# Masks first, late weights held back, one row of data in two halves, and a new order of steps: attention and a mixture-of-experts block on eight cores

## The chip, the cores and the metric

One Trainium2 chip, eight cores, each with the same program on two of the sixteen sequences. A core has TensorE (PE, with its weight loads shown as PEld), VectorE (DVE), ScalarE (ACT), GpSimd (POOL) and SyncE (SP); SP and ACT issue the DMAs here, each on a queue of its own (q1 and q10 in the profile), and both queues are served by the core's 16 DMA engines. The metric is the device time of the slowest core in microseconds; the number that counts is the median of a kernel's runs.

## The reference, cut to what matters

```python
x = x + xattn(layernorm(x), ctx, query_mask, kv_mask)      # 16 query heads, 4 key heads, width 16, rotary embedding
x = x + ffn(layernorm(x))                                  # the block below; B, T, D = 16, 256, 256

scores = where(kv_mask & query_mask, Q @ K.T * scale, finfo.min)
out = softmax(scores) @ V ; out = out @ w_out

x1 = x + silu(pw_w @ causal_conv3(x) + pw_b)
rw = top-2 softmax of (x1 @ router_w + router_b), spread over 8 experts
combined = sum_e rw[e] * silu(x1 @ expert_w[e] + expert_b[e])
h = rmsnorm(x1 + combined @ out_w + out_b)
return h + (gelu(h @ down + b) @ up + b)
```

Both masks are inputs. A row of the query mask multiplies the scale of the queries, and a key mask becomes a penalty column of the keys, so the first score needs both.

## The kernel before, in words

A core has two sequences of 256 tokens, cut into four tiles of 128 tokens (tiles 0 and 1 are the first sequence). For each tile: centre the tokens, turn them, project the queries (`q_proj`), apply the rotary table (`rope_q_part`), split the result into a high part (`q_first` on ACT) and a rest (`q_rest` on POOL), turn the heads (`q_turn`) and pack them (`q_pack` on ACT). Keys go the same way once for each sequence (`kv`, `rope_k_part`, `k_first`, `k_rest`, `k_turn`, `k_pack0`, `k_pack1`). Then come eight `scores` matmuls for a tile, of which DVE takes row maxima (`maxima`); the negated maxima (`negate`) are turned, copied and written by a small DMA into spare rows of the queries (`max_rows`); 8 chunks of transposed scores (`scores_T`) follow, each exponentiated on ACT (`exp_chunk`), then `values`, the output projection, the second norm, the convolution, the router, four chunks of two experts for each tile (`experts` on PE, `expert_silu` on ACT, `mix` on DVE), and the tail of each tile (`mix_turn`, `mix_out`, `h_turn`, `down`, `up`, `store`).

The expert weights are loaded in fp32 (2 MB) and split by the kernel into a high part (`experts_first` on ACT, four pieces, each waiting for the whole load) and a rest (`experts_rest` on POOL, eight pieces).

What sets the order: every engine runs its own in-order program. A table `AT` gives each step of each tile a beat, and for each beat an engine goes through its steps in a fixed sequence of `due(...)` loops (DVE from line 969, ACT from line 701, POOL from line 537, PE from line 1268). A beat is not a time: what comes later in an engine's program waits behind what stands before it, and a step waits on semaphores for its data. So a step that waits for a load holds everything that stands behind it on its engine. The masks are such a step: `masks` (DVE, line 777) waits for the key mask and for the small query mask `tok_m8` (0.5 KB, four bytes in each of 128 partitions).

On SP's queue stand, in this order, the two inputs and contexts, then `w_late` (840 KB), `w_experts` (2048 KB), `w_up` and three small ones (lines 406 to 415). On ACT's queue stand `w_kv`, `w_q`, the two rotary tables, the key mask (128 copies of 512 bytes) and `tok_m8` (lines 575 to 581). Five `keep_warm` groups of small matmuls on a zero tile stand in PE's program, and 18 at its start.

Of the kernel before, what the change touches and what calls it, by code (L numbers as in the profile page):

```python
# [51 lines left out]
WARM = (3, 3, 5, 5, 17)  # L52
# [6 lines left out]
for _name, _size in W_SIZES:  # L59
# [4 lines left out]
EARLY, LATE, UP_AT, EXPERTS_AT = W_AT["q"][1], W_AT["down"][1], W_AT["up"][0], W_AT["experts"][0]  # L64
# [52 lines left out]
    "h_first": (207, 218, 227, 232),
    "gelu": (222, 223, 231, 234),
    "late_first": (45,),
    "experts_first": (35, 37, 39, 43),  # L120
    "ln1_stats": (10, 15, 26, 32),
    "centre": (14, 31, 33, 45),
    "masks": (11,),
    "ln1_scales": (22, 67),
    "key_column": (16,),
    "rope_k_part": (18, 53),
    "k_rest": (25, 63),
    "k_pack1": (28, 29, 65, 74),
# [5 lines left out]
    "normalise": (87, 112, 133, 166),
    "add_stats": (93, 123, 145, 174),
    "apply_norm": (108, 128, 149, 179),
    "conv": (114, 135, 163, 185),
    "silu_residual": (121, 143, 172, 196),
    "u_rest": (127, 147, 177, 201),
    "top_two": (126, 148, 182, 203),  # L140
    "mix": (138, 140, 150, 155, 159, 167, 170, 179, 189, 191, 193, 198, 208, 210, 213, 217),
    "mix_rest": (178, 195, 216, 222),
    "scale_h": (202, 204, 223, 229),
    "result": (224, 230, 231, 234),
    "scale_norm_w": (70,),
    "keep_warm": (11, 17, 39, 41, 55),
    "key_turn": (13,),
    "x_turn": (16, 32, 40, 49),
    "kv": (14, 43),
    "q_proj": (18, 35, 51, 69),  # L150
    "k_turn": (20, 27, 64, 72),
    "q_turn": (28, 30, 45, 47, 75, 78, 80, 81),
# [1222 lines left out]
```

## Time and profile before

| | us |
|---|---|
| median of 3 runs (lowest, highest) | 146.62 (145.56, 147.5) |
| the profiled execution's own time | 147.9 |
| its span on the slowest core, core 2 | 146.1 |
| spans of the eight cores | 140.3 to 146.1 |
| busy on core 2: PE, DVE, ACT, POOL | 111.4, 87.7, 70.6, 40.3 |

The profile follows one execution on its slowest core. The span runs from the first to the last instruction; the execution's own time is 1.8 us longer than the span, and 1.3 us above the median of the runs. Lines `L...` are lines of the kernel before. In the page's view of 40 slices of 3.65 us each, the DMA engines are busy in the first six slices and all but idle afterwards, DVE shows nothing in slices 3 to 6, and from slice 9 on PE is busy nine tenths or more in nearly every one. The chain of work that ended last can be followed back only to 127.97 us there, so the start is read from waits and from the timeline.

### The profile page before, as it was taken

How to read it: one execution, taken by the hardware profiler on the slowest of the kernel's cores; microseconds unless marked ns; L12 is line 12 of the kernel's file. 1: busy time of each engine (PE TensorE's matmuls, PEld its weight loads, DVE VectorE, ACT ScalarE, POOL GpSimd, SP SyncE). 2: the span in 40 equal slices, each digit the busy share in tenths (PEclk: the TensorE clock that was granted, in tenths of full speed). 3: DMA queues.
4: the chain of work that ended last, by engine and by line, in shares of the span. 5: the costliest groups of instructions: out<-in, count | busy, mean ns of one | idle time of the engine just before them, and what ended most of it. 6: DMA issues, size and time to landing. Idle time of an engine off the chain costs nothing. (4 is left out here: it accounts for less than half of the span.)

```text
span 146.1 us, 1933 instructions; the slowest of 8 cores (140.3 to 146.1 us)
## 1 busy us (share of the span) xinstructions
PE 111.4 (76%) x615; PEld 82.9 (57%) x615; DVE 87.7 (60%) x203; ACT 70.6 (48%) x141; POOL 40.3 (28%) x84
## 2 busy tenths in 40 slices
PE   7400140859697499989999996499999999998992
PEld 4200130558366375566465785367678889987851
DVE  6600005678999976988976625272377768758241
ACT  0420000238680187747577798945364364344830
POOL 7500204213699501200200150033000250570440
PEclk9955555557999968999999999975899999999997
DMA  4999880000000000000000000000000000000022
GB/s 136 210 240 168 245 288 13 0 0 0 9 4 0 4 0 0 2 4 4 4 0 4 4 2 0 0 0 0 0 2 0 4 0 0 0 2 4 0 72 72
DMA packets 3258, 5.48 MB, mean 38 GB/s; under 512 B 1264, under 2 KB 2352, under 8 KB 3120
## 3 DMA queue, kind: packets, MB, share of 16 engines
q1 hardware_dynamic: 2240, 4.77, 12.0%
q10 hardware_dynamic: 1008, 0.59, 2.5%
q8 instruction: 5, 0.08, 0.2%
q14 instruction: 5, 0.04, 0.1%
HBM read 4.74 MB, written 0.52 MB: 36 GB/s over the span
## 5 line engine op out<-in xcount | busy, mean ns | idle before, releaser
L855 DVE TENSOR_REDUCE mx<-bank 128x2 f32<-128x512 f32 x32 | 21.2, 687 | 1.9 <-PE bank L1130 1.6
L645 ACT ACTIVATE probs<-bank 128x512 f32<-128x512 f32 x32 | 18.0, 595 | 6.4 <-PE bank L1151 5.6
L942 DVE SCALAR_TENSOR_TENSOR raw<-raw,rw 128x256 f32<-128x256 f32 x28 | 13.9, 497 | 9.5 <-ACT raw L683 8.4
L1130 PE MATMUL bank<-kz,q_pair 128*128 128x512 f32 x32 | 14.6, 476 | 4.3 <-DVE mx L855 4.2
L1024 PE MATMUL bank<-w_hi,q_tok 128*128 128x512 f32 (+1 forms) x40 | 16.9, 422 | 0.6 <-DVE q_tok L896 0.6
L1151 PE MATMUL bank<-q_pair,kz 128*128 128x256 f32 x64 | 13.8, 326 | 3.4 <-ACT probs L645 3.3
L683 ACT ACTIVATE raw<-bank 128x512 f32<-128x512 f32 x16 | 9.6, 598 | 13.9 <-PE bank L1030 9.8
L1025 PE MATMUL bank<-w_lo,q_tok 128*128 128x512 f32 (+1 forms) x40 | 15.8, 396 | 0.0
L1026 PE MATMUL bank<-w_hi,q_tok 128*128 128x512 f32 (+1 forms) x40 | 15.8, 395 | 0.0
L444 POOL TENSOR_SCALAR rstd<-mv 128x1 f32<-128x1 f32 (+1 forms) x6 | 1.6, 269 | 50.2 <-DVE mv L886 46.0
L1151 PEld LDWEIGHTS bank<-q_pair,kz 128*128 128x128 f32 x64 | 10.4, 203 | 7.8 <-ACT probs L645 7.2
L1030 PE MATMUL bank<-bias_rows,ones_b 128*128 128x512 f32 (+3 forms) x28 | 10.9, 389 | 0.0
L780 DVE TENSOR_REDUCE any_key<-key_m 128x2 f32<-128x512 uint8 x1 | 0.7, 686 | 16.4 <-DMA tok_m<-in_qmask_tok 16.4
L1130 PEld LDWEIGHTS bank<-kz,q_pair 128*128 128x128 f32 x32 | 6.1, 193 | 7.6 <-DVE mx L855 5.8
L573 ACT ACTIVATE xT<-bank 128x256 f32<-128x256 f32 x4 | 1.5, 377 | 18.1 <-PE bank L1035 18.1
L501 POOL TENSOR_TENSOR w_lo<-raw,w_hi 128x512 fp32r<-128x512 f32 x8 | 10.0, 1277 | 0.2 <-ACT w_hi L573 0.2
L1118 PE MATMUL bank<-unit,probs 128*128 128x1 bf16 x4 | 0.2, 165 | 12.3 <-POOL probs L475 12.3
L1024 PEld LDWEIGHTS bank<-w_hi,q_tok 128*128 128x128 f32 x40 | 8.1, 204 | 2.2 <-issue 1.1
L1111 PE MATMUL bank<-warm 128*128 128x256 bf16 x51 | 8.3, 325 | 1.1 <-POOL warm L448 1.1
L1164 PE MATMUL bank<-probs,v_aug 128*32 128x512 f32 x64 | 8.9, 630 | 0.2 <-ACT probs L645 0.2
L1026 PEld LDWEIGHTS bank<-w_hi,q_tok 128*128 128x128 f32 x40 | 8.1, 203 | 1.7
L1025 PEld LDWEIGHTS bank<-w_lo,q_tok 128*128 128x128 f32 x40 | 8.1, 203 | 1.1
(130 smaller groups left out, 231.7 us busy)
## 6 DMA issues: line engine op xcount, KB each, us to landing
raw<-in_w_experts SPq DMA_DIRECT2D x1, 2048.0 KB, 19.9
raw<-in_w_late SPq DMA_DIRECT2D x1, 840.0 KB, 13.4
x<-in_x_tok SPq DMA_DIRECT2D x2, 256.0 KB, 4.8
ctx_T<-in_ctx_T SPq DMA_DIRECT2D x2, 256.0 KB, 6.5
out_y<-probs SPq DMA_DIRECT2D x4, 128.0 KB, 1.7
raw<-in_w_q ACTq DMA_DIRECT2D x1, 256.0 KB, 6.0
w_kv<-in_w_kv ACTq DMA_DIRECT2D x1, 128.0 KB, 3.1
norm_w<-in_norm_w SPq DMA_DIRECT2D x1, 128.0 KB, 16.5
```

What stands on the lines that cost most here:

```text
L501: g.tensor_tensor(wx_part(w_lo, c, WX_RESTS), wx_part(raw, c, WX_RESTS), wx_part(w_hi, c, WX_RESTS).bitcast(F32), ALU.subtract).then_inc(S ...
L645: s_.activation(probs[:, kt, grp], ST_BANK[m % 2], ACT.Exp).then_inc(S["exp_ready"], 1)
L683: s_.activation(flat(ys[n % 4]), EX_BANK[n % 4], ACT.Silu).then_inc(S["ys_ready"], 1)
L855: v.tensor_reduce(mx[:, i].rearrange("p (a y) -> p a y", a=2)[:, :, c], S_BANK[n % 2].rearrange("p (a n) -> p a n", a=2), axis=AX.X, op=AL ...
L942: v.scalar_tensor_tensor(acc[i], ys[n % 4][:, k], weight, acc[i], ALU.mult, ALU.add).then_inc(S["comb_step"], 1)
L1024: t.matmul(dst, l_hi, r_hi, start=start, stop=False)
L1025: t.matmul(dst, l_hi, r_lo, start=False, stop=False)
L1026: return t.matmul(dst, l_lo, r_hi, start=False, stop=stop)
L1030: return t.matmul(dst, ones_b[0:rows, :], bias_rows[0:rows, at:at + n], start=False, stop=True)
L1130: t.matmul(S_BANK[n % 2], q_pair[:, s, c, q * P:(q + 1) * P], keys_of(s, c % NG), start=True, stop=True).then_inc(S["s_mm"], 1)
L1151: last = t.matmul(ST_BANK[m % 2][:, half * T:(half + 1) * T], kz[:, s, K_SLOTS[grp][half], kt * P:(kt + 1) * P], q_pair[:, s, grp::NG, q * ...
L1164: last = t.matmul(PV_BANK[32 * grp:32 * grp + 32], v_aug[:, s, kt, grp], probs[:, kt, grp], start=(kt == 0), stop=(kt == NT - 1))
```

## The change

Four things. On SP, the first input is loaded as two halves of 128 KB with the first context between them, each half with a semaphore of its own, and SP then waits until the key mask, the query mask and `w_q` have landed before it issues the late weights and all that follows on its queue. On ACT's queue both masks are issued first, then `w_kv`, `rope_k`, `w_q`, `rope_q`. The statistics of tile 0 wait for the first half alone. And all beats of `AT` are new, with seven `keep_warm` groups in place of five.

```diff
-WARM = (3, 3, 5, 5, 17)
+WARM = (3, 3, 23, 8, 2, 4, 1)
...
-    "masks": (11,),
+    "masks": (21,),
...
         @block.sync
         def _(sp):
-            sp.dma_start(x[:, 0], a["x_tok"][0]).then_inc(S["x_in0"], 16)
+            sp.dma_start(x[:, 0, 0], a["x_tok"][0][:, 0]).then_inc(S["x_in00"], 16)
             sp.dma_start(ctx_T[:, 0], a["ctx_T"][0]).then_inc(S["ctx_in0"], 16)
+            sp.dma_start(x[:, 0, 1], a["x_tok"][0][:, 1]).then_inc(S["x_in0"], 16)
             sp.dma_start(x[:, 1], a["x_tok"][1]).then_inc(S["x_in1"], 16)
             sp.dma_start(ctx_T[:, 1], a["ctx_T"][1]).then_inc(S["ctx_in1"], 16)
+            sp.wait_ge(S["key_in"], 16)
+            sp.wait_ge(S["tok_in"], 16)
+            sp.wait_ge(S["w_q_in"], 16)
             sp.dma_start(raw[:, EARLY:LATE], a["w_late"]).then_inc(S["w_late_in"], 16)
             sp.dma_start(raw[:, EXPERTS_AT:], a["w_experts"]).then_inc(S["wx_in"], 16)
...
-            act.dma_start(w_kv[:, 0:2].rearrange("p a k n -> p (a k n)"), a["w_kv"]).then_inc(S["w_kv_in"], 16)
-            act.dma_start(raw[:, 0:EARLY], a["w_q"]).then_inc(S["w_q_in"], 16)
-            act.dma_start(rope_q, a["rope_q"]).then_inc(S["rope_q_in"], 16)
-            act.dma_start(rope_k, a["rope_k"]).then_inc(S["rope_k_in"], 16)
             act.dma_start(key_m8.rearrange("p b t -> p (b t)"),
                           a["key_mask"].rearrange("b t -> (b t)").partition_broadcast(P)).then_inc(S["key_in"], 16)
             act.dma_start(tok_m8, a["qmask_tok"]).then_inc(S["tok_in"], 16)
+            act.dma_start(w_kv[:, 0:2].rearrange("p a k n -> p (a k n)"), a["w_kv"]).then_inc(S["w_kv_in"], 16)
+            act.dma_start(rope_k, a["rope_k"]).then_inc(S["rope_k_in"], 16)
+            act.dma_start(raw[:, 0:EARLY], a["w_q"]).then_inc(S["w_q_in"], 16)
+            act.dma_start(rope_q, a["rope_q"]).then_inc(S["rope_q_in"], 16)
...
             def ln1_stats(i):
                 s, q = seq(i)
-                dve.wait_ge(S[f"x_in{s}"], 16)
+                dve.wait_ge(S["x_in00"], 16)
+                if i > 0:
+                    dve.wait_ge(S[f"x_in{s}"], 16)
```

VectorE, from the end of its first statistics, before: `any_key`, `tok_m` and `alive` are the step `masks`, `xc` is the centring of tile 0.

```order
L755 BN_STATS st<-x 128x6
L758 BN_AGGR mv<-st 128x2
L780 TENSOR_REDUCE any_key<-key_m 128x2
L781 CAST tok_m<-tok_m 128x4
L782 TENSOR_TENSOR alive<-tok_m,any_key 128x4
L764 TENSOR_SCALAR xc<-x,mv 128x256
```

And with the change:

```order
L770 TENSOR_SCALAR xc<-x,mv 128x256
L761 BN_STATS st<-x 128x6
L764 BN_AGGR mv<-st 128x2
L809 TENSOR_TENSOR rk<-bank,rope_k 128x128 x2
L815 COPY v_aug<-bank 128x8x16
L820 TENSOR_TENSOR kf<-rk 128x64 x2
L825 COPY kf<-kf 128x2x16
L786 TENSOR_REDUCE any_key<-key_m 128x2
L787 CAST tok_m<-tok_m 128x4
```

The centring of tile 0 stood behind the masks; now it and the rotary step of the first keys stand ahead of them.

ScalarE, from the first packed keys (`kz`) to the first exponentials, before: `w_hi` is a piece of the expert weights (the one of 512 columns belongs to the late weights), `q_pair` is `q_pack`, `q_tok` is `q_first`.

```order
L573 ACTIVATE kz<-bank 64x4x128 x2
L573 ACTIVATE q_pair<-bank 128x4x128 x2
L573 ACTIVATE xT<-bank 128x256
L573 ACTIVATE w_hi<-raw 128x1024 x3
L573 ACTIVATE q_tok<-qf 128x64x8
```

And with the change:

```order
L577 ACTIVATE kz<-bank 64x4x128 x2
L577 ACTIVATE xT<-bank 128x256
L577 ACTIVATE q_tok<-qf 128x64x8
L577 ACTIVATE w_hi<-raw 128x1024
L577 ACTIVATE q_pair<-bank 128x4x128 x2
L577 ACTIVATE q_tok<-qf 128x64x8
L577 ACTIVATE xT<-bank 128x256 x2
L577 ACTIVATE w_hi<-raw 128x1024 x2
L577 ACTIVATE w_hi<-raw 128x512
L577 ACTIVATE k_tok<-kf 128x20x16
L577 ACTIVATE q_pair<-bank 128x4x128 x2
```

The first piece of the expert weights, which waits for the whole load, stood behind the first two packed queries; now it stands ahead of them.

ScalarE again, around the first two expert chunks (`raw` is `expert_silu`, `probs` is `exp_chunk`), before:

```order
L683 ACT_TABLE_LOAD
L683 ACTIVATE raw<-bank 128x512
L660 ACTIVATE z<-bank 128x2x128
L663 ACTIVATE mid<-bank,columns 128x128 x2
L645 ACT_TABLE_LOAD
L645 ACTIVATE probs<-bank 128x512 x2
L573 ACTIVATE mid<-bank 128x256
L683 ACT_TABLE_LOAD
L683 ACTIVATE raw<-bank 128x512
L645 ACT_TABLE_LOAD
L645 ACTIVATE probs<-bank 128x512
```

And with the change:

```order
L687 ACT_TABLE_LOAD
L687 ACTIVATE raw<-bank 128x512
L577 ACTIVATE mid<-bank 128x256
L649 ACT_TABLE_LOAD
L649 ACTIVATE probs<-bank 128x512 x2
L687 ACT_TABLE_LOAD
L687 ACTIVATE raw<-bank 128x512
L577 ACTIVATE mid<-bank 128x512
```

The second expert chunk stood ahead of the last exponentials, which then needed their table once more; now it stands behind all of them, and two of the five table loads between the first exponential and the last expert chunk are gone.

## Rows read from the trace of the kernel before

**Rows 1.** Waits of the whole span: us in total, times, longest.

```profile
DVE any_key L780 <- DMA tok_m<-in_qmask_tok: 16.4, 1, 16.4
...
PE bank L1151 <- ACT probs L645: 3.3, 2, 2.1
```

**Rows 2.** Timeline of VectorE: start, us, what.

```profile
25.24 0.35 DVE L764 TENSOR_SCALAR xc<-x,mv 128x256 f32<-128x256 f32 x1 [0.18 <-DVE alive L782]
...
44.79 1.19 DVE L865 SCALAR_TENSOR_TENSOR neg_max<-mx,neg_max 128x16 fp32r<-128x16 f32 x1
```

**Rows 3.** DMA issues: size, us from issue to landing.

```profile
raw<-in_w_experts SPq DMA_DIRECT2D x1, 2048.0 KB, 19.9
raw<-in_w_late SPq DMA_DIRECT2D x1, 840.0 KB, 13.4
...
tok_m<-in_qmask_tok ACTq DMA_DIRECT2D x1, 0.5 KB, 20.1
```

**Rows 4.** Timeline of SP's queue: issue of the expert weights.

```profile
3.04 0.43 SPq L411 DMA_DIRECT2D raw<-in_w_experts  x1
```

**Rows 5.** Windows while loading; the last columns are PE clock, DMA share, GB/s.

```profile
1.00:9.00 8.00, 4.03 (x21) 2.77 (x21) 4.71 (x6) 2.74 (x4) 4.19 (x7) 0.92 0.91 228
9.00:16.00 7.00, 0.00 (x0) 0.00 (x0) 0.00 (x0) 0.00 (x0) 0.00 (x0) 0.50 0.91 166
16.00:22.20 6.20, 2.29 (x12) 1.97 (x12) 0.00 (x0) 0.00 (x0) 0.96 (x2) 0.50 0.89 279
```

**Rows 6.** Windows by stage: length, busy PE, PEld, DVE, ACT, POOL, clock.

```profile
34.64:51.09 16.45, 12.13 (x73) 8.79 (x72) 15.66 (x25) 8.25 (x15) 13.32 (x14) 0.99 0.02 4
51.09:97.10 46.01, 40.77 (x246) 27.57 (x245) 31.42 (x75) 34.99 (x66) 4.94 (x13) 0.96 0.01 2
97.10:143.98 46.88, 45.20 (x241) 36.17 (x241) 27.28 (x72) 21.29 (x52) 13.26 (x37) 0.93 0.03 9
```

**Rows 7.** Timeline of ScalarE, around the first packed queries.

```profile
33.75 0.60 ACT L573 ACTIVATE q_pair<-bank 128x512 fp32r<-128x512 f32 x1 [0.20 <-PE bank L1105]
...
35.36 2.95 ACT L573 ACTIVATE w_hi<-raw 128x1024 fp32r<-128x1024 f32 x3
```

**Rows 8.** Timeline of TensorE: the first scores, a group of warming matmuls.

```profile
34.64 1.11 PE L1130 MATMUL bank<-kz,q_pair 128*128 128x512 f32 x2
...
46.24 2.02 PE L1111 MATMUL bank<-warm 128*128 128x256 bf16 x17
```

**Rows 9.** Groups by line, VectorE, 34.64 to 51.09: busy us, mean ns.

```profile
L814 DVE TENSOR_TENSOR kf<-rk 128x64 f32<-128x64 f32 x2 | 2.0, 1028 | 0.0
L764 DVE TENSOR_SCALAR xc<-x,mv 128x256 f32<-128x256 f32 x2 | 1.6, 779 | 0.0
L847 DVE TENSOR_TENSOR qf<-rq 128x256 f32<-128x256 f32 x1 | 1.5, 1543 | 0.0
...
L819 DVE COPY kf<-kf 128x32 f32<-128x32 f32 x1 | 1.1, 1142 | 0.0
...
L803 DVE TENSOR_TENSOR rk<-bank,rope_k 128x128 f32<-128x128 f32 x2 | 0.5, 276 | 0.0
...
L809 DVE COPY v_aug<-bank 128x128 f32<-128x128 f32 x1 | 0.3, 275 | 0.0
```

**Rows 10.** The same view of VectorE, 25 to 35.4.

```profile
L832 DVE CAST kz<-bank 64x512 fp32r<-64x512 f32 x2 | 1.4, 694 | 0.8 <-PE bank L1082 0.8
...
L847 DVE TENSOR_TENSOR qf<-rq 128x256 f32<-128x256 f32 x1 | 0.4, 424 | 0.0
L814 DVE TENSOR_TENSOR kf<-rk 128x64 f32<-128x64 f32 x2 | 0.4, 218 | 0.0
```

**Rows 11.** Groups by line, ScalarE, 51.09 to 97.1: table loads.

```profile
L683 ACT ACT_TABLE_LOAD x2 | 2.6, 1283 | 0.0
L645 ACT ACT_TABLE_LOAD x2 | 2.6, 1283 | 0.0
```

**Rows 12.** Windows with the columns of Rows 6: first core 1, then core 2.

```profile
96.00:104.00 8.00, 8.00 (x43) 5.62 (x42) 4.89 (x14) 5.13 (x9) 1.30 (x5) 1.00 0.00 1
...
96.00:104.00 8.00, 8.00 (x30) 6.13 (x23) 3.24 (x11) 3.27 (x6) 2.49 (x9) 0.57 0.00 0
```

More of the change, by code:

```diff
@@ L134 @@
[L134 to L145, printed above, removed]
@@ L146 @@
-    "keep_warm": (11, 17, 39, 41, 55),
-    "key_turn": (13,),
[L148 to L152, printed above, removed]
+    "late_rest": (62,),
+    "experts_rest": (36, 39, 44, 46, 49, 52, 55, 57),
+    "root2": (110, 125, 155, 188),
+    "route_gap": (131, 147, 192, 211),
+    "routing": (145, 160, 195, 212),
+    "root3": (207, 209, 232, 235),
+    "residual": (215, 217, 237, 238),
@@ new lines @@
+    "ident_first": (7,),
+    "wq_permute": (12, 12),
+    "x_first": (17, 30, 40, 41),
+    "k_first": (21, 47),
+    "q_first": (31, 39, 57, 68),
+    "k_pack0": (27, 29, 53, 59),
+    "q_pack": (36, 37, 48, 49, 65, 70, 80, 84),
+    "max_rows": (67, 85, 102, 122),
+    "exp_chunk": (
+        74, 75, 77, 78, 81, 86, 88, 89, 90, 95, 96, 97, 99, 103, 106, 107, 108, 111, 114, 115, 120, 121,
+        127, 128, 129, 133, 135, 138, 141, 142, 149, 153),
+    "o_copy": (93, 112, 136, 158),
+    "on_first": (105, 119, 148, 179),
@@ new lines @@
+    "z_taps": (116, 131, 168, 192),
+    "gate_tanh": (126, 140, 178, 203),
+    "u_first": (137, 143, 179, 203),
+    "route_tanh": (144, 159, 195, 212),
+    "expert_silu": (144, 154, 160, 164, 165, 171, 172, 182, 183, 188, 195, 199, 212, 214, 219, 221),
+    "mix_first": (197, 198, 225, 229),
+    "square": (207, 208, 231, 234),
+    "h_first": (217, 218, 237, 239),
+    "gelu": (226, 230, 240, 241),
+    "late_first": (46,),
+    "experts_first": (34, 42, 44, 51),
+    "ln1_stats": (10, 11, 13, 16),
@@ new lines @@
+    "centre": (15, 26, 27, 31),
+    "masks": (21,),
+    "ln1_scales": (27, 32),
+    "key_column": (24,),
+    "rope_k_part": (17, 44),
+    "k_rest": (23, 49),
+    "k_pack1": (32, 34, 57, 59),
+    "rope_q_part": (28, 35, 54, 65),
+    "maxima": (
+        39, 40, 41, 47, 50, 51, 53, 60, 68, 70, 71, 73, 76, 77, 79, 80, 86, 87, 89, 90, 92, 95, 96, 98, 102,
+        103, 105, 106, 110, 112, 114, 117),
+    "negate": (62, 82, 99, 119),
+    "normalise": (100, 116, 143, 175),
+    "add_stats": (108, 123, 153, 186),
@@ new lines @@
+    "apply_norm": (113, 129, 157, 190),
+    "conv": (120, 133, 170, 194),
+    "silu_residual": (127, 141, 179, 204),
+    "u_rest": (138, 144, 182, 208),
+    "top_two": (131, 146, 192, 211),
+    "mix": (148, 158, 160, 164, 168, 173, 177, 183, 199, 201, 206, 209, 215, 217, 221, 224),
+    "mix_rest": (198, 198, 227, 230),
+    "scale_h": (212, 213, 234, 237),
+    "result": (235, 238, 239, 243),
+    "scale_norm_w": (43,),
+    "keep_warm": (11, 17, 20, 29, 36, 55, 67),
+    "key_turn": (13,),
@@ L173 @@
+    "x2_turn": (115, 130, 166, 191),
+    "pointwise": (122, 136, 175, 200),
+    "router": (129, 145, 190, 208),
+    "experts": (141, 147, 156, 160, 163, 167, 171, 178, 183, 187, 192, 197, 209, 212, 217, 220),
+    "mix_turn": (195, 196, 223, 226),
+    "mix_out": (202, 205, 228, 231),
+    "h_turn": (215, 216, 236, 238),
+    "down": (224, 225, 238, 239),
+    "up": (233, 235, 241, 242),
 }
```

86 lines of the change are left out of this document (21 added, 65 removed).

## The prediction, made before the changed kernel ran

> **What bounds the kernel now.** I read the waits first. The longest wait of a working engine on a load is VectorE's: `masks` waits 16.4 us for `tok_m`, half a kilobyte that lands 20.1 us after its issue [rows 1, 3]. Behind that step stands the centring of tile 0, which starts only at 25.24 us [rows 2]; the input had long been there. The windows while loading say why so little data takes so long: the DMA engines are nine tenths busy from 1 to 22.2 us at 228, 166 and 279 GB/s [rows 5], and the mask stands last on ACT's queue while SP's queue pours out `w_late` and `w_experts`. PE does almost nothing meanwhile, its granted clock goes to 0.50 (1.2 of 2.4 GHz), and the first scores start at 34.64 [rows 5, 8].
>
> From there I cut the span into stages [rows 6]. Stage A runs from the start to the first scores, 34.64 us. Stage B runs to the first exponential, 16.45 us; VectorE is busy for 15.66 of it, so it is the bound there. Stage C runs to the end of the last exponential, 46.0 us; PE is busy for 40.8 and ACT for 35.0, and they wait for each other. Stage D runs to the last result, 46.9 us; PE is busy for 45.2. The output then takes another 2.1.
>
> **Stage A.** With both masks first on their queue, the wait of 16.4 us goes. What is late next is the expert load: the new order on ScalarE puts the first piece of `w_hi`, which waits for the whole of `w_experts`, ahead of the first two packed queries, and the first scores wait for those. So I need the time U at which the experts land. Before it was 3.04 + 19.9 = 22.9 us [rows 3, 4]. The bytes are the same and the engines were nine tenths busy all the way, so moving the small packets forward shortens nothing; SP's new wait adds a hole, from the landing of `w_q` to the first late byte. SP needs 0.43 us to issue [rows 4], and I put the hole at 1.4 us, an estimate from the empty first microsecond of the span plus that issue. U = 24.3.
>
> The ends: 1.54 MB (the early loads without `rope_q`) at 228 GB/s from 1 us on, and half a microsecond to land, put `w_q` at 8.3. Then the hole, 2.96 MB of late weights and 0.7 us of landing: at 279 GB/s U = 20.9, at 166 GB/s U = 28.1 [rows 5]. I stay near the middle because the whole transfer before ran at such a mixture.
>
> After U come a piece of `w_hi` (2.95 / 3 = 1.0), one packed query (0.6) and 0.3 to the scores [rows 7, 8]: 26.2 in place of 34.64, that is **-8.4**. An early U could give little more: centring at about 8.6 us, then the 9.1 us that the chain took from there to the packed query [rows 2, 7], the masks (about 1.9 us, now inside this chain), and 23 warming matmuls, at half clock about 5 us (2.02 / 17 x 23 x 2) [rows 8], give packed queries at 24.6, so -9.7 at best.
>
> What is queued behind SP's wait are `w_up`, the biases, the columns and `norm_w`. POOL's `bias_terms`, ACT's `late_first` and VectorE's `scale_norm_w` wait for them; at 279 GB/s they follow the experts within 0.7 us, before those steps are due, so nothing is added. The halved input lets statistics of tile 0 start earlier, but its centring stands behind the statistics of tile 2, which need the second input: nothing.
>
> The Trainium skill, page "DMA: Bandwidth & Descriptors", section "Anatomy of one DMA", speaks against a hold: it gives every DMA (measured there on another path) a fixed cost near 2 us, most of it between the last byte and the semaphore. By that figure the hole would be 2.0 and the sum 0.6 us more.
>
> **Stage B.** Its VectorE work before the first negated maxima grows. Out go two centrings, 1.6 us, and a short aggregate, 0.2. In come the key step of the second sequence (2.0 + 1.1 + 0.5 + 0.3, which before ran just after the maxima), two key packings (1.4) and two shorter ones (0.6 together): 5.9 [rows 9, 10]. The rotary step of tile 1 is exchanged for that of tile 2. Net +4.1, and I add 1.0 for waits on a PE that restarts at half clock: **+5.1**. The turn of the maxima, the small DMA and the first `scores_T` stay the same. Lower end: the long ones are long because POOL is busy for 13.3 of the 16.45 us [rows 6]. The pair `kf` takes 2.0 there and 0.4 without POOL, `qf` 1.5 and 0.4 [rows 9, 10], and the copy would lose about 0.9: +0.5. Upper end: waits of 3 us: +7.1. I stay high, since `experts_rest` lands in this stage again.
>
> The Trainium skill, page "SBUF — State Buffer", section "Who interferes with whom", says that a VectorE instruction with two SBUF inputs and a GpSimd one that reads SBUF block each other for a whole instruction, and that a reduction never does. The long `kf` and `qf` agree; by that rule every such step in the new stage B waits again, which is the high value.
>
> **Stage C.** In the new order, the second expert chunk no longer stands among the exponentials: one pair of table loads, 2.6 us, leaves [rows 11]. Two `q_first`, two key packings, two packed queries and one expert chunk leave ACT for other stages, some 4.2 us at 0.6 each as in [rows 7]. So ACT is 6.8 us lighter. PE loses a projection, five turns, one `values` and one scores, about 3.4 us by the differences of starts where they run back to back. PE waited 3.3 us for exponentials [rows 1], in the stretch where the tables are swapped. I take **-5.0** of 46.0, ends -3.4 and -6.8.
>
> **Stage D.** The list is nearly the same. On core 2 the granted clock was 0.57 from 96 to 104 us with PE fully busy, on core 1 it was 1.00 [rows 12]: (1 - 0.57) x 8 = 3.4 us. It fell after the thin stretch before it. The thin stretch should be shorter, but the slowest of eight cores is the likeliest to catch a fall elsewhere: **-1.7**, ends 0 and -3.4.
>
> **The sum.** -8.4 + 5.1 - 5.0 - 1.7 = -10.0. Span 146.1 - 10.0 = 136.1, own time 137.9 with the 1.8 us around it. This execution stands 1.3 us above the median of the runs, so the forecast is 146.6 - 10.0 = **136.6 us**.
>
> **Rivals.**
> 1. *The late weights crawl at 166 GB/s.* U = 28.1 and A gains 4.6 in place of 8.4: 140.4. For it: 7 us at this rate in the loading windows. Against it: the small packets of the masks ran beside it just then.
> 2. *The middle gains nothing.* C and D keep their waits and their clock fall: 146.6 - 8.4 + 5.1 = 143.3. For it: the tables are still swapped three times. Against it: ACT's list is lighter, and that does not depend on luck.
> 3. *More than forecast.* B at its low end and D without a fall: 136.6 - 4.6 - 1.7 = 130.3. For it: the rest on POOL may run while VectorE does maxima. Against it: VectorE sums seven tenths of other work there.
> 4. *Slower.* ScalarE stands at the first `w_hi` until the experts are there, so the time follows U one to one. The kernel is 2% slower when U is 37.3 or more (24.3 + 149.6 - 136.6), a late rate of 2.96 MB / 27 us = 110 GB/s. Against it: no window was that slow; for it: all eight cores start the same 2.96 MB at about the same moment, which nothing in the trace shows.
> 5. *The change does not do what it says:* the mask still lands late. It would have to land after about 12 us to matter at all, because everything ends at U. Then about 144.
>
> **Chances.** Forecast 0.56 (its own range 133 to 140), rival 1 0.13, rival 2 0.10, rival 3 0.13, rival 4 0.05, rival 5 0.03. The range holds the forecast, rivals 1 and 3 and half of rival 2: **130 to 143**. A measurement of this kernel tells about 2% from no change, 143.7 to 149.5. Faster 0.87 (forecast, 1, 3 and most of 2), within 2% 0.08, slower 0.05.
>
> **What would show it.** Right: VectorE's wait for the mask gone, centring near 9 us; ScalarE waiting for the expert load until about 24 with PE idle beside it; first scores near 26; first exponential near 48; three table loads between the exponentials and the experts, not five; PE's wait for `probs` under 1 us. Wrong: the first scores much before 25 (then the weights do not hold the start), stage B under 18 us (then VectorE was not its bound), or stage C still near 46.

## The result: 132.25 us, and where the 14 us came from

The changed kernel takes 132.25 us (median of 4 runs, 130.33 to 133.68), the kernel before 147.05 (median of 4). The ratio is 0.894, with an interval from 0.878 to 0.910. The forecast was 136.6 with a range of 130 to 143. Some executions fall into a slower state; medians of times are over all runs, ratios and their intervals, here and below, over the undisturbed runs alone (a dash where too few were left).

The profiled execution of the changed kernel took 133.68 us, with a span of 131.9 on its slowest core, core 6; the other cores end between 122.6 and 129.6. Core 6 lay above the others in this execution (its early loads came late and its clock was low in B), so each stage is given for this core and as a median over the eight cores. The stages are those of the prediction, cut at the same instructions: A to the first scores, B to the first exponential, C to the last exponential (here by its start, so C is 0.6 us shorter than in [rows 6]), D to the last result (by its start as well).

| | A | B | C | D |
|---|---|---|---|---|
| before, core 2 | 34.6 | 16.4 | 45.5 | 47.0 |
| after, core 6 | 28.5 | 20.8 | 36.1 | 43.9 |
| difference | -6.1 | +4.4 | -9.4 | -3.1 |
| forecast | -8.4 | +5.1 | -5.0 | -1.7 |
| before, median of the cores | 33.7 | 16.5 | 44.8 | 47.0 |
| after, median of the cores | 25.2 | 19.1 | 35.6 | 43.9 |

The four differences sum to -14.2, which is the difference of the two spans. Against the forecast, A gave 2.3 us less, B cost 0.7 less, C gave 4.4 more and D 1.4 more.

First the start. These are waits of the changed kernel over the whole span (total, times, longest):

```profile
DVE mx L861 <- PE bank L1136: 12.1, 10, 7.0
...
ACT w_hi L577 <- DMA raw<-in_w_experts: 6.7, 1, 6.7
ACT w_qp L596 <- DMA raw<-in_w_q: 6.5, 1, 6.5
...
PE bank L1136 <- ACT q_pair L577: 6.2, 1, 6.2
```

VectorE's 16.4 us for the mask [rows 1] are gone. In their place stands the wait that the prediction named: ScalarE for the experts, and PE for ScalarE. The timelines give the order (start, length, what, idle before); first VectorE, then SP's queue, ScalarE and TensorE:

```profile
11.84 0.58 DVE L770 TENSOR_SCALAR xc<-x,mv 128x256 f32<-128x256 f32 x1
...
14.17 0.68 DVE L786 TENSOR_REDUCE any_key<-key_m 128x2 f32<-128x512 uint8 x1
```

```profile
12.58 0.33 SPq L414 DMA_DIRECT2D raw<-in_w_late  x1
12.95 0.43 SPq L415 DMA_DIRECT2D raw<-in_w_experts  x1
```

```profile
26.84 1.06 ACT L577 ACTIVATE w_hi<-raw 128x1024 fp32r<-128x1024 f32 x1 [6.75 <-DMA raw<-in_w_experts]
27.80 1.06 ACT L577 ACTIVATE q_pair<-bank 128x512 fp32r<-128x512 f32 x2
```

```profile
28.53 0.77 PE L1136 MATMUL bank<-kz,q_pair 128*128 128x512 f32 x1 [6.17 <-ACT q_pair L577]
```

The centring of tile 0 starts at 11.84 where it started at 25.24 [rows 2], but PE then stands idle for 6.17 us until 28.53. On all eight cores the first piece of `w_hi` waits for the experts (1.7 to 6.8 us), and the first scores start 1.7 us after they land. The loads of this core (size, us from issue to landing) answer to [rows 3]:

```profile
raw<-in_w_experts SPq DMA_DIRECT2D x1, 2048.0 KB, 13.9
raw<-in_w_late SPq DMA_DIRECT2D x1, 840.0 KB, 6.2
...
raw<-in_w_q ACTq DMA_DIRECT2D x1, 256.0 KB, 9.9
```

`w_q` lands at 2.6 + 9.9 = 12.5, SP issues at 12.58, and the experts land at 12.95 + 13.9 = 26.9. The windows of the start (length, then busy PE, PEld, DVE, ACT, POOL, clock, DMA share, GB/s) answer to [rows 5]:

```profile
1.00:9.00 8.00, 4.91 (x25) 3.19 (x25) 5.13 (x7) 1.59 (x2) 4.80 (x8) 1.00 0.55 117
...
13.50:14.00 0.50, 0.50 (x3) 0.06 (x1) 0.50 (x4) 0.45 (x2) 0.33 (x3) 1.00 0.00 0
...
15.00:16.00 1.00, 1.00 (x10) 0.87 (x9) 0.90 (x6) 0.00 (x0) 0.00 (x0) 1.00 0.69 215
16.00:22.20 6.20, 5.92 (x48) 4.85 (x46) 4.70 (x13) 1.85 (x4) 0.73 (x1) 1.00 1.03 304
22.20:25.00 2.80, 0.15 (x2) 0.00 (x0) 0.14 (x1) 0.00 (x0) 0.00 (x0) 0.85 0.92 355
```

From 1 to 9 us this core moved 117 GB/s (228 before), the late loads came at 304 and 355 (166 and 279 before), and between them lies a hole, of which one row of several stands here: no bytes from 12.5 to about 14.8. The other cores moved 150 to 196 GB/s from 1 to 9 us; at 196 about all of the early loads, 1.57 MB, are through by 9 us. The last row also shows PE with 0.15 us of work in 2.8.

Now the stages behind it, in the columns of [rows 6]:

```profile
28.53:49.38 20.85, 15.93 (x66) 11.93 (x67) 17.82 (x30) 9.98 (x19) 12.87 (x12) 0.75 0.01 2
49.38:86.00 36.62, 35.02 (x223) 24.86 (x226) 25.40 (x64) 27.92 (x57) 3.74 (x13) 0.97 0.01 3
86.00:129.75 43.75, 42.36 (x246) 34.10 (x238) 27.94 (x72) 21.94 (x53) 13.17 (x35) 1.00 0.02 7
```

Read PE in C: 40.77 us of work became 35.02 (-5.75), and 46.01 - 40.77 = 5.24 of standing idle became 1.60 (-3.64). Work and idle time always add up to the stage; what the rows tell is that both fell. The same holds where the clock was full all through C: core 1 before had 39.1 of work and 5.3 idle, core 2 after has 34.0 and 1.7. In D the granted clock is 1.00 from end to end, where it was 0.93 [rows 6]. In B the clock fell to 0.75: PE came out of its idle stretch at the half level, in this window of the first part of B:

```profile
28.53:36.00 7.47, 7.24 (x29) 6.07 (x29) 5.44 (x10) 4.03 (x7) 6.69 (x7) 0.61 0.02 3
```

PE is busy for 7.24 of 7.47 us at 0.61, and VectorE waits for it. On core 2 of the same execution B took 19.1.

### The profile page after: what moved, and what is told of

Its sections match the earlier page's. It is cut to its first block, busy times and chain, and to the rows that moved or that the text cites. A ratio compares the mean times of both kernels' runs of the same rounds, so it can differ in the third digit from the quotient of the medians.

```text
span 131.9 us, 1959 instructions; the slowest of 8 cores (122.6 to 131.9 us)
## 1 busy us (share of the span) xinstructions
PE 109.3 (83%) x626; PEld 83.2 (63%) x626; DVE 85.8 (65%) x203; ACT 66.9 (51%) x139; POOL 40.5 (31%) x84
## 4 chain that ended last, share of the span: by engine, by line
PE 60%; DMA 18%; DVE 10%; ACT 3%; issue 3%; ACTq 2%; POOL 1%; SPq 0%; DVEq 0%
DMA raw<-in_w_experts 11%; DMA raw<-in_w_q 7%; PE bank L1136 7%; PE bank L1030 7%; PE bank L1157 7%; PE bank L1032 6%; PE bank L1031 6%; PE bank L1170 5%; PE bank L1036 4%; PE bank L1041 3%; PE bank L1207 3%; DVE mx L861 3%; PE bank L1191 3%; DVE kf L820 2%; PE bank L1180 1%
## 5 line engine op out<-in xcount | busy, mean ns | idle before, releaser
L861 DVE TENSOR_REDUCE mx<-bank 128x2 f32<-128x512 f32 x32 | 21.4, 688 | 12.2 <-PE bank L1136 12.1
L1136 PE MATMUL bank<-kz,q_pair 128*128 128x512 f32 x32 | 16.7, 556 | 9.5 <-ACT q_pair L577 6.2
L1030 PE MATMUL bank<-w_hi,q_tok 128*128 128x512 f32 (+1 forms) x40 | 15.9, 399 | 0.0
L948 DVE SCALAR_TENSOR_TENSOR raw<-raw,rw 128x256 f32<-128x256 f32 x28 | 13.9, 497 | 3.1 <-ACT raw L687 2.2
L687 ACT ACTIVATE raw<-bank 128x512 f32<-128x512 f32 x16 | 9.6, 597 | 12.3 <-PE bank L1036 11.1
L1136 PEld LDWEIGHTS bank<-kz,q_pair 128*128 128x128 f32 x32 | 7.3, 236 | 12.9 <-issue 6.4
L1031 PE MATMUL bank<-w_lo,q_tok 128*128 128x512 f32 (+1 forms) x40 | 14.9, 372 | 0.0
L1032 PE MATMUL bank<-w_hi,q_tok 128*128 128x512 f32 (+1 forms) x40 | 14.9, 372 | 0.0
L1157 PE MATMUL bank<-q_pair,kz 128*128 128x256 f32 x64 | 13.2, 317 | 1.1 <-ACT probs L649 1.1
L448 POOL TENSOR_SCALAR rstd<-mv 128x1 f32<-128x1 f32 (+1 forms) x6 | 1.4, 229 | 39.7 <-DVE mv L892 39.5
L1157 PEld LDWEIGHTS bank<-q_pair,kz 128*128 128x128 f32 x64 | 10.6, 207 | 4.2 <-ACT probs L649 2.7
L1117 PE MATMUL bank<-warm 128*128 128x256 bf16 x62 | 10.6, 331 | 1.1 <-POOL warm L452 1.1
L1117 PEld LDWEIGHTS bank<-warm 128*128 128x128 bf16 x62 | 7.1, 119 | 3.2 <-POOL warm L452 1.1
L1030 PEld LDWEIGHTS bank<-w_hi,q_tok 128*128 128x128 f32 x40 | 7.5, 189 | 2.0 <-issue 1.0
L1032 PEld LDWEIGHTS bank<-w_hi,q_tok 128*128 128x128 f32 x40 | 7.5, 188 | 1.4
L577 ACT ACTIVATE w_hi<-raw 128x1024 fp32r<-128x1024 f32 (+1 forms) x5 | 4.6, 966 | 6.7 <-DMA raw<-in_w_experts 6.7
L1052 PE MATMUL bank<-w_kv,ctx_T 128*128 128x128 f32 x16 | 4.0, 429 | 3.0 <-POOL w_kv L463 3.0
## 6 DMA issues: line engine op xcount, KB each, us to landing
raw<-in_w_experts SPq DMA_DIRECT2D x1, 2048.0 KB, 13.9
```

The costliest lines, as they stand in the source:

```text
L861: v.tensor_reduce(mx[:, i].rearrange("p (a y) -> p a y", a=2)[:, :, c], S_BANK[n % 2].rearrange("p (a n) -> p a n", a=2), axis=AX.X, op=AL ...
L948: v.scalar_tensor_tensor(acc[i], ys[n % 4][:, k], weight, acc[i], ALU.mult, ALU.add).then_inc(S["comb_step"], 1)
L1030: t.matmul(dst, l_hi, r_hi, start=start, stop=False)
L1031: t.matmul(dst, l_hi, r_lo, start=False, stop=False)
L1032: return t.matmul(dst, l_lo, r_hi, start=False, stop=stop)
L1117: t.matmul(WARM_AT, warm[:, 0:P], warm, start=True, stop=True)
```

## The experiments

Twelve kernels, each a small edit away from the changed kernel or from another experiment, were run beside the kernel before. Stages are medians over the eight cores, in us; `w_q` is its landing.

| | time | ratio to before | A | B | C | D | `w_q` |
|---|---|---|---|---|---|---|---|
| after | 132.25 | 0.894 [0.878, 0.910] | 25.2 | 19.1 | 35.6 | 43.9 | 11.0 |
| e1_loads_only | 135.15 | 0.921 [0.914, 0.928] | 19.5 | 18.9 | 44.3 | 45.6 | 11.0 |
| e2_table_only | 135.24 | 0.922 [0.914, 0.930] | 29.6 | 18.6 | 35.6 | 43.9 | 7.1 |
| e3_no_hold | 128.78 | 0.876 [0.865, 0.887] | 24.1 | 18.6 | 35.6 | 43.9 | 11.9 |
| e4_swap_tables | 137.16 | - | 25.2 | 19.1 | 40.9 | 43.4 | 10.4 |
| e5_key_copies | 129.94 | 0.883 [0.875, 0.890] | 25.5 | 19.4 | 36.0 | 43.9 | 9.8 |
| e6_experts_later | 128.54 | 0.874 [0.865, 0.884] | 21.5 | 21.3 | 35.6 | 43.9 | 10.7 |
| e8_no_hold_later | 131.09 | 0.891 [0.883, 0.898] | 24.3 | 21.2 | 35.6 | 43.9 | 12.4 |
| e9_no_hold_later_copies | 129.67 | - | 22.8 | 21.4 | 35.6 | 43.9 | 10.7 |
| e7_both | 127.62 | 0.869 [0.864, 0.873] | 21.8 | 21.4 | 35.6 | 43.9 | 9.7 |
| e10_whole_input | 132.27 | - | 25.5 | 19.2 | 35.6 | 43.9 | 10.6 |
| e11_less_warming | 125.12 | 0.851 [0.848, 0.854] | 19.6 | 21.2 | 35.6 | 43.9 | 9.9 |
| e12_less_warming_changed | 131.02 | 0.890 [0.887, 0.894] | 26.1 | 19.4 | 35.6 | 43.9 | 10.8 |

**The loads alone, the order alone.** e1 keeps the old table of beats with the new loads, e2 the new table with the old loads:

```diff
 e1:
-WARM = (3, 3, 23, 8, 2, 4, 1)
+WARM = (3, 3, 5, 5, 17)
 ... (AT as before)
 e2:
-            sp.wait_ge(S["key_in"], 16)
-            sp.wait_ge(S["tok_in"], 16)
-            sp.wait_ge(S["w_q_in"], 16)
 ... (all loads as before)
```

> The new loads (masks first, halves, late weights held) with the old order of steps. Theory, the four stages add up: the masks land near 7 us, so the centring starts near 10 and the first scores near 21 instead of 34.6; then ScalarE stands at its three pieces of w_hi (old place, behind the first packed queries) until the experts land at 22 to 27, 8 to 11 us earlier than the 35.4 of before. Stages C and D as before, 45 and 47 us, with five table loads. Time 136 to 139. Rival, the new order is what gains: with the old order the start is given back at the w_hi pieces and at the half clock, time 143 or more.

> The new order of steps with the old loads. Theory: the masks still land at 20 to 23 us, but centring and the rotary step of the keys no longer stand behind them; first scores at 31 to 34 (before 34.6), stage B 20 to 21 us, stage C 36, stage D 44. Time 136 to 139, so the order alone is worth about as much as the loads alone. Rival, the order pays only with the early masks: first scores later than before and PE thin in stage C, time 145 or more.

Measured: 135.15 and 135.24, both a little below the 136 to 139 that I expected. Each part alone is worth about 8%, both together 10.6%. The stages tell why they don't add up. With the loads alone A falls to 19.5, lower than with both, because in the old order nothing early waits for the experts; but C stays at 44.3. With the order alone C and D fall in full (35.6, 43.9), but A is 29.6 (31 to 34 expected), as the mask is still late; B is 18.6 where I expected 20 to 21. The load of `tok_m` on its slowest core:

```profile
tok_m<-in_qmask_tok ACTq DMA_DIRECT2D x1, 0.5 KB, 18.4
```

So the order alone makes the gain of C and D, and the new order takes back some of what the new loads give in A.

**The hold.**

```diff
 e3:
-            sp.wait_ge(S["key_in"], 16)
-            sp.wait_ge(S["tok_in"], 16)
-            sp.wait_ge(S["w_q_in"], 16)
```

> The changed kernel without SP's wait ahead of the late weights. Theory: the masks are first on their queue anyway and land before 10 us; w_q is later by 1 to 4 us because its packets share the engines with w_late; the experts land 1 to 3 us earlier, since the hole of 1.4 us is gone, and ScalarE's first w_hi starts earlier by as much. Time 129.5 to 133 (the changed kernel: 132.2), so within 2%. Rival, the hold is what makes the masks and w_q early: w_q lands at 16 us or later, first scores at 31 or later, time 136 or more.

Measured: 128.78 (127.81 to 130.14), below every run of the changed kernel (130.33 to 133.68); the two intervals of the ratio overlap by a little. SP's issues and the loads on its slowest core:

```profile
3.04 1.24 SPq L411 DMA_DIRECT2D raw<-in_w_late  x1
4.33 1.13 SPq L412 DMA_DIRECT2D raw<-in_w_experts  x1
```

```profile
raw<-in_w_experts SPq DMA_DIRECT2D x1, 2048.0 KB, 16.9
...
raw<-in_w_q ACTq DMA_DIRECT2D x1, 256.0 KB, 10.6
key_m<-in_key_mask ACTq DMA_DIRECT2D x1, 64.0 KB, 4.6
tok_m<-in_qmask_tok ACTq DMA_DIRECT2D x1, 0.5 KB, 6.5
```

The masks land by 8.5 us on every core without any hold: being first on their queue is enough. The experts land at 19.2 to 21.7, where the changed kernel had 19.8 to 26.8. On six of the eight cores the first piece of `w_hi` now finds them there, as on the slowest one (no wait in its row):

```profile
22.40 1.05 ACT L574 ACTIVATE w_hi<-raw 128x1024 fp32r<-128x1024 f32 x1
```

There the chain behind `w_q`, which lands 0.9 us later than with the hold, sets the first scores. So taking the hold away moves A only from 25.2 to 24.1 in the median, but the slowest core from 28.5 to 25.4. My expectation put the cost of the hold below this; the rival, that the hold makes the masks early, falls.

**The swap of ScalarE's tables.** The second expert chunk goes back among the exponentials:

```diff
 e4:
-    "expert_silu": (144, 154, 160, ...
+    "expert_silu": (141, 147, 160, ...
```

> The changed kernel with the first two expert chunks put back among the last exponentials on ScalarE, so that it loads its tables five times from there on, as before, instead of three. Theory one, the swap itself was most of what stage C lost: stage C grows by 4 to 6 us (two loads of 1.28 and the waits of PE behind them), the granted clock falls again after it and stage D grows by up to 3; time 137 to 141. Theory two, stage C is shorter because work moved out of it: it grows by 2.6 us at most, no clock fall, time 132 to 135.

Measured: 137.16 (135.0 to 138.72). C goes from 35.6 to 40.9, D does not grow (43.4). ScalarE's groups in C on core 0 (busy, mean ns), and PE's wait there:

```profile
L687 ACT ACT_TABLE_LOAD x2 | 2.6, 1283 | 0.0
L649 ACT ACT_TABLE_LOAD x2 | 2.6, 1283 | 0.0
```

```profile
PE bank L1157 <- ACT probs L649: 2.7, 4, 1.6
```

In the changed kernel each of these loads stands there once, and PE's wait is 1.1. The 5.3 us of C have three parts. On cores 2 and 7, whose clock stayed full through C, it takes 39.7, 4.1 more: 2.6 is idle time of PE (1.7 became 4.3), as much as the two loads take, and 1.4 is work that stood behind the last exponential before, of which D gives back 0.5. On five others the clock fell within C. On core 0 PE stood idle, then the clock was at 1.2 GHz for 3.4 us (columns as in [rows 6]):

```profile
78.03 0.79 PE L1157 MATMUL bank<-q_pair,kz 128*128 128x256 f32 x2 [1.58 <-ACT probs L649]
```

```profile
77.90:81.30 3.40, 3.27 (x9) 2.58 (x9) 1.59 (x6) 1.76 (x4) 1.75 (x7) 0.50 0.01 2
```

On cores 0, 1, 5 and 6 this makes C 41.1 to 41.2; on core 3 the half clock lasts from 78.2 to 85.0 and reaches into D (45.0). So the theory's clock fall came, though earlier than it said and mostly not in D. At full clock the pair costs 3.5 us of C and D together. The time spreads widely, from just above the second theory's range into the first's.

**The key mask.** Both kernels read it 128 times, the same 512 bytes for each partition. In e5 it stands in memory as 128 copies:

```diff
 e5:
-                          a["key_mask"].rearrange("b t -> (b t)").partition_broadcast(P)).then_inc(S["key_in"], 16)
+                          a["key_mask"]).then_inc(S["key_in"], 16)
 ...
-            "key_mask": f(key_mask[own]),
+            "key_mask": f(np.broadcast_to(key_mask[own].reshape(1, B * T), (P, B * T))),
```

> The changed kernel, but the host lays the key mask out as 128 equal rows, so that the 64 KB load reads 128 different rows of 512 bytes instead of the same 512 bytes 128 times. Theory: the repeated reading is what slowed the early loads (117 GB/s from 1 to 9 us on the slowest core, 228 before): w_q lands at 8 to 9 us instead of 11, SP's wait ends 2 us earlier, the experts land 2 us earlier, stage A is about 23 instead of 25, time 129 to 131. Rival, the many small packets at the front cost it, whatever they read: w_q lands at 10.5 to 11.5, time 131 to 133.5.

Measured: 129.94. The loads on its slowest core:

```profile
raw<-in_w_q ACTq DMA_DIRECT2D x1, 256.0 KB, 8.0
key_m<-in_key_mask ACTq DMA_DIRECT2D x1, 64.0 KB, 2.7
```

The mask takes 2.7 us where it took 4.6 to 6.1 on the slowest cores of after, e1, e3, e4, e6 and e8 (over all cores 2.5 to 3.8 here, 3.5 to 6.3 in after). From 1 to 9 us every core moves 188 to 196 GB/s, and `w_q` lands 1.1 us earlier in the median (9.8, not the 8 to 9 expected). But the first scores are not earlier (25.5 in the median), since they wait for the experts, and these land no earlier either (23.8 in the median, 23.5 in after), though SP issues them 1.1 us sooner; why the late loads take longer here is open. The time lies in the theory's range, then, but not by its mechanism. The 1.7% in the time is a narrower spread between the cores; the interval overlaps that of the changed kernel, so I take this as a gain for the early loads and as open for the time.

**The experts behind the packed queries.** All steps that wait for the expert load, or for what is queued behind it, get later beats. In e8 the hold is taken away as well, and in e9 the copies of e5 are added to that:

```diff
 e6:
-    "experts_first": (34, 42, 44, 51),
+    "experts_first": (47, 50, 51, 52),
-    "experts_rest": (36, 39, 44, 46, 49, 52, 55, 57),
+    "experts_rest": (48, 49, 51, 52, 53, 54, 55, 57),
 ... (bias_terms, bias_row, late_first, scale_norm_w likewise)
 e8 and e9, besides:
-            sp.wait_ge(S["key_in"], 16)
-            sp.wait_ge(S["tok_in"], 16)
-            sp.wait_ge(S["w_q_in"], 16)
```

> The changed kernel with the four pieces of w_hi, their rests on POOL, the bias terms and the scaling of norm_w moved behind the first packed queries and the first key step of the second sequence, so that nothing ahead of the first scores waits for a late load. Theory, the late load holds the start: first scores at 21 to 22.5 us on every core instead of 21.5 to 28.5, the slowest core gains most; stage B 19 to 22, C 36, D 44; time 127.5 to 130. Rival, the start is given back in stage B, where the weight pieces then collide with the rest: B grows by as much as A shrinks, time 131 to 133.

> The last one also without SP's wait. Theory: the start is now bound by w_q and the chain behind it (w_q at 11 to 14 us without the wait, first scores some 10 us after), so the wait no longer costs anything at the start, but the experts land 2 us earlier in stage B: time 127 to 129.5, within 1% of the one before and of the kernel without the wait alone (128.8). Rival, the two gains add: 125 to 126.5.

> The last one with the key mask also laid out as 128 rows. If the repeated reading slows the early loads, w_q lands 2 to 3 us earlier than in the last one, first scores near 20, time 125 to 127. If it does not, as the last one within 1%.

Measured: 128.54, 131.09 and 129.67. e6 confirms that the experts held the first scores: A falls to 21.5, B grows by 2.2 because the splitting on ScalarE and POOL now falls into it. On core 5, for one, POOL splits for 10.3 us without a break, and PE waits in B for the rest of the queries that stands behind it:

```profile
PE bank L1111 <- POOL q_tok L470: 4.9, 1, 4.9
```

e8 was a miss. Without the hold, `w_q` needs this long on its slowest core:

```profile
raw<-in_w_q ACTq DMA_DIRECT2D x1, 256.0 KB, 12.8
```

It lands at 12.4 in the median in place of 10.7, and A goes from 21.5 to 24.3, where e3 has it too. So the hold is a trade: it makes `w_q` early and the experts late. With the experts' split ahead of the first scores (after against e3) it costs about 3 us (3.5 by the medians, 2.6 by the ratios); with the split behind them (e6 against e8) it gives 2.5. The intervals overlap a little in the first pair and touch in the second. e9 shows that the copies bring `w_q` back to 10.7 without a hold. Its time and its first scores (22.8) still miss the 125 to 127 and the 20 that I expected; what else delays them comes out in e7 and e11.

**Hold, later experts and copies together.** e7 is e6 with the copies of e5.

> The changed kernel with its hold, the expert and late-weight steps moved behind the packed queries (as in e6_experts_later), and the key mask stored as 128 copies (as in e5_key_copies). Theory: with nothing early waiting for the experts, the first scores wait for the w_q load alone. The hold keeps it early (10.7 us in e6), the copies bring it forward by 1.1 us (11.0 to 9.9 in e5). So w_q lands at 9.5 to 10, first scores at 20.5 to 21.5, time 126.5 to 128.5 (e6 was 128.54). Rival: VectorE's chain of centring and key steps, which waits for the second input, sets the first scores, not w_q. Then the first scores stay at 21.6 and the time within 1% of e6, 128 to 129.8, however early w_q is.

Measured: 127.62 (127.35 to 127.71). The time is in the theory's range, but A is the rival's: `w_q` is earlier by another 1.0 and the first scores are where they were (21.8). So `w_q` alone does not set them. The cores fall into two groups, three with first scores at 19.4 to 20.0 and five at 21.5 to 22.4. TensorE's timeline on core 0, and then on core 4:

```profile
12.05 2.67 PE L1117 MATMUL bank<-warm 128*128 128x256 bf16 x23
...
19.51 0.47 PE L1136 MATMUL bank<-kz,q_pair 128*128 128x512 f32 x1
```

```profile
13.36 4.27 PE L1117 MATMUL bank<-warm 128*128 128x256 bf16 x23
...
22.41 0.47 PE L1136 MATMUL bank<-kz,q_pair 128*128 128x512 f32 x1
```

From 8 to 19 us the granted clock was 1.00 on core 0 and 0.69 on core 4:

```profile
8.00:19.00 11.00, 8.80 (x67) 7.13 (x66) 8.18 (x30) 3.88 (x9) 3.78 (x8) 1.00 0.84 270
...
8.00:19.00 11.00, 9.77 (x55) 7.42 (x55) 7.16 (x28) 2.73 (x6) 3.39 (x8) 0.69 0.68 199
```

The 23 warming matmuls stand on PE ahead of the turns of the first keys, and on five cores they run partly at half clock. Where they take 2.7 us, the first scores come 10.0 to 10.4 us after `w_q`, elsewhere 11.8 to 12.6. So the chain still starts with `w_q`, and what was gained there went into the half clock, not into VectorE's chain as the rival has it. In e9 the 23 took 4.0 us or more on five cores, in e6 on none, which accounts for most of its later first scores.

**Fewer warming matmuls.** One number in e7 (e11), and the same in the changed kernel (e12):

```diff
-WARM = (3, 3, 23, 8, 2, 4, 1)
+WARM = (3, 3, 4, 8, 2, 4, 1)
```

> The kernel of e7_both with 4 matmuls in place of 23 in the third group of warming. In e7_both the first scores started at 19.4 to 20.0 us on the three cores where these 23 took 2.67 us (full clock) and at 21.5 to 22.4 where they took 3.6 to 4.4 (half clock on part of them). Theory: what sets the first scores there is PE's own order, the turns of the first keys stand behind the 23. Taking 19 away gives 19/23 of 2.67 to 4.37, 2.2 to 3.6 us: first scores at 17 to 19, time 124.5 to 126. Rival: the 23 give back what they take, PE's clock goes to the half level in the stretch up to the first scores on more cores and in stage B: the turns, the projections and the scores run at half speed there, and the time stays within 1% of e7_both (126.4 to 128.9) or is above it.

> The changed kernel with 4 matmuls in place of 23 in the third group of warming. Theory: here the first scores wait for the experts, PE stood idle for 6.2 us ahead of them on the slowest core, so the 23 are hidden and taking them away brings the first scores no earlier (24 to 26.5 median, 25.2 before). The time stays within 1.5% of 132.25: 130.3 to 134.2. Rival: the warming is what keeps the scores of stage B at full clock. Without it stage B grows from 19.1 to 21 or more and the time is 134 to 136.

Measured: 125.12 (124.81 to 125.17) and 131.02. In e11 the first scores come 2.2 us earlier (19.6 in the median, 17 to 19 expected) and the time falls by 2.5. TensorE on core 6, the slowest:

```profile
13.98 0.90 PE L1117 MATMUL bank<-warm 128*128 128x256 bf16 x4
...
19.65 0.47 PE L1136 MATMUL bank<-kz,q_pair 128*128 128x512 f32 x1
```

The rival, a colder stretch behind it, does not show: B is 21.2 (21.4 in e7), C and D are the same. In e12 the same 19 matmuls are worth nothing that these runs can tell (A 26.1 against 25.2), since PE has only to wait longer for the experts (3.8 to 7.1 us ahead of the first scores, 1.1 to 6.2 in after). e11 is the fastest kernel of this study, 14.9% below the kernel before.

**The halves of the input.** e10 loads the first sequence in one piece again.

```diff
 e10:
-            sp.dma_start(x[:, 0, 0], a["x_tok"][0][:, 0]).then_inc(S["x_in00"], 16)
+            sp.dma_start(x[:, 0], a["x_tok"][0]).then_inc(S["x_in0"], 16)
 ...
-            sp.dma_start(x[:, 0, 1], a["x_tok"][0][:, 1]).then_inc(S["x_in0"], 16)
```

> The changed kernel with the first sequence's input in one load again (256 KB), all else as changed. Theory (as predicted): the halves are worth nothing, because the centring of tile 0 stands behind the statistics of tile 2, which need the second input. Time 130.5 to 134, first scores within 1 us of the changed kernel's (25.2 median over the cores). Rival: the halves bring the first statistics and with them the whole chain forward. Then the first scores come later by the 1 to 2.5 us that VectorE waits between the statistics of tile 0 and tile 1, and the time is 133.5 to 135.

Measured: 132.27, A 25.5: the halves are worth nothing that these runs can tell. VectorE on its slowest core (columns as above):

```profile
6.15 0.36 DVE L758 BATCH_NORM_STATS2 st<-x 128x6 f32<-128x256 f32 x1
...
6.75 0.40 DVE L758 BATCH_NORM_STATS2 st<-x 128x6 f32<-128x256 f32 x1
...
9.79 0.43 DVE L758 BATCH_NORM_STATS2 st<-x 128x6 f32<-128x256 f32 x1 [2.32 <-DMA x<-in_x_tok]
...
10.51 0.36 DVE L767 TENSOR_SCALAR xc<-x,mv 128x256 f32<-128x256 f32 x1
```

The first statistics start at 6.15 either way, behind VectorE's own clearing, and the centring waits for the statistics of tile 2, which wait for the second input.

## Why the prediction was right, and which of its terms were not

The direction, the range and the order of events were right; the time was 4.3 us too high, since C and D gave more than their terms and A gave less. That it came no further off is in part luck, as errors cancel within A, within B and between the stages.

**Stage A, -8.4 forecast, -6.1 measured on the slowest core.** The step "what is late next is the expert load" holds (e6 takes it away). Its U was 24.3 and came out at 26.9, by three errors that partly cancel. The early loads were priced at 228 GB/s, read with the old order of loads; on core 6 it was 117, so `w_q` landed at 12.5 in place of 8.3: +4.2. That is not because the late loads no longer ran beside them: in e3 they do, and the cores move 121 to 224 GB/s. The mask, now first and read 128 times from the same bytes, has a part in it, as with rows of its own all cores move 188 to 196 (e5). `w_q` still landed at 9.8 in the median there; the rest is open. The hole was 2.3 in place of 1.4: +0.9. And the late bytes, alone on the engines, took about 12.1 us in place of 14.6: -2.5. The centring was to come near 9 and came at 11.84, as the second input landed only at 11.1; with everything waiting for the experts that cost nothing. The hole was not the same on every core: from the landing of `w_q` to the first late packet it was 2.2 to 2.4 us on cores 0, 2 and 6 and 1.0 to 1.3 on the other five. For the hole the prediction quoted the Trainium skill, page "DMA: Bandwidth & Descriptors", section "Anatomy of one DMA", with a fixed cost near 2 us; that figure is nearer on those three cores, my 1.4 on the five. "At best -9.7", which the prediction gave for an early U, was wrong as well: with the experts out of the way A came to 21.5 in the median (e6), 12 us below before, and on core 1 of the changed kernel itself, where the experts landed at 19.8, it was 21.5 too. Rival 1, a crawl of the late weights, did the reverse of what it said.

**Stage B, +5.1 forecast, +4.4 measured (+2.6 in the median).** The forecast is about the work ahead of the negated maxima, so the stage is cut at their end, in these windows of before and of after:

```profile
34.64:45.98 11.34, 9.22 (x50) 6.36 (x48) 10.58 (x17) 7.51 (x12) 9.68 (x12) 0.98 0.03 4
45.98:51.09 5.11, 2.91 (x23) 2.43 (x24) 5.08 (x10) 0.74 (x3) 3.64 (x3) 1.00 0.01 3
```

```profile
28.53:45.45 16.92, 13.12 (x54) 10.04 (x54) 14.19 (x23) 8.60 (x15) 12.13 (x11) 0.73 0.01 1
45.45:49.38 3.93, 2.80 (x12) 1.90 (x13) 3.62 (x7) 1.38 (x4) 0.74 (x1) 0.83 0.02 4
```

VectorE's work ahead of that point grew by 3.6 us (10.58 to 14.19), where I had 4.1, and its waits by 2.0 (0.76 to 2.73), where I had 1.0; PE's granted clock was 0.73 there. That is +5.6. The stretch behind it, which was to stay the same, got 1.2 shorter, and this is what brought the sum back under the forecast. The list of what comes in was right; the second step of the negated maxima took 0.18 us where it took 1.19 [rows 2], and of the two `qf` the one beside POOL's splitting took 1.18 and the other 0.43, where one took 1.5. The long `kf` came out as the Trainium skill has it on the page "SBUF — State Buffer", section "Who interferes with whom" (two SBUF inputs beside a GpSimd that reads SBUF): two took 0.35 us ahead of POOL's splitting and this beside it:

```profile
L820 DVE TENSOR_TENSOR kf<-rk 128x64 f32<-128x64 f32 x2 | 2.4, 1252 | 0.0
```

**Stage C, -5.0 forecast, -9.4 measured.** This is the term that failed, by its size. The prediction had PE's work falling by 3.4 us and ScalarE's by 6.8, and took a value between them, as if the stage followed one engine or the other. But PE's idle time comes on top of its work, and both fell: 5.75 of work (the 3.4 was an undercount: by PE's groups in C, the turns of queries and keys fell by 2.7, `values` by 0.9, the projection by 1.0 and the scores of both kinds by 1.2) and 3.64 of idle time. ScalarE's 6.8 came out (6.9 between two cores at full clock), but it is not what the stage follows. e2 gets all of it with the old loads, so it is the order, and e4 shows that the pair of table loads carries 2.6 of the 3.6 of idle time.

**Stage D, -1.7 forecast, -3.1 measured,** near the lower end of its bounds. Nearly all of it is the clock: core 1, which kept its full clock, had 44.1 in D before. The fall of the clock [rows 12] came near the end of C on seven cores before, and with the old order in e1 on six (D from 44.1 to 47.0). It came on no core of any kernel with the new order but e4, and there, with one pair of table loads put back, on five. In the 4 us before each of these 18 falls PE was busy for only 1.9 to 2.6 us. So the swap of ScalarE's tables, with the waits that it makes for PE, brings the fall on. It does not decide it alone: cores 2 and 7 of e4 had the same waits (1.58 and 1.05 us) and kept their clock, and why is open.

**What it costed at nothing.** The halves: confirmed (e10). What is queued behind the hold: POOL waited 6.3 us for the biases on core 6, but in the shadow of the experts. The hold itself: costed only through its hole in U, which is right in kind; that the masks need no hold (e3) the prediction did not ask. PE's wait for `probs` was forecast under 1 us and is 1.1. The three table loads are there. The 23 warming matmuls: counted only in the bound for an early U, where e11 shows them to be worth 2.2 us of A.

**Rivals.** Rival 3 gave 130.3, nearer to 132.25 than my forecast was; its second half (D without a fall) came true, but the larger part of the extra gain came from C and not from a cheap B. Rival 4 (slower if U passes 37.3) had the right lever, one to one, and U was 26.9. Rivals 2 and 5 fell at C and at the masks, which landed by 8.4 us on every core.

## What to carry to other kernels

In a stage where one engine does most of the work, add up that engine's work and its idle time and ask of each what the change does to it; a table swap on the engine that feeds it costs idle time as long as the table loads, and here it could bring a stretch at half clock behind it. Holding back bulk loads trades the early loads against the late ones, so find out first which of the two the next step waits for: the same three waits cost about 3 us here and gave 2.5 once the experts stood later. A work item that is hidden today (23 warming matmuls behind a load) becomes part of the bound when the load is no longer waited for.

## What the runs showed of the hardware

128 reads of the same 512 bytes, first on their queue, took 3.5 to 6.3 us in after, 128 rows of their own 2.5 to 3.8 (e5), and the loads beside them went with it: from 1 to 9 us the cores moved 117 to 196 GB/s in after and 188 to 196 in e5, with the late loads beside them 121 to 224 in e3 and 201 to 218 in e9. The clock fell to 1.2 GHz for 3.4 or 6.8 us on 18 of 24 cores in the three traces that have the table swap at the end of C (before, e1, e4), and on none of 88 in the other eleven. SP's issue of `w_late` took 0.33 us behind the hold (after) and 0.6 to 2.9 right behind the early loads in e8, where `w_q` was late too; with the copies (e9) it took 0.43 on seven cores and 0.93 on one. VectorE's reductions of 128x512 took 686 to 688 ns in the mean in each of these kernels, whatever POOL did beside them.
